# Reciprocals for heads 0 to 3 and powers for heads 4 to 15 in a two-layer attention and MoE kernel, with paired PSUM banks and split weight loads

**Profile.** One profiled execution on the slowest core, in us unless ns is written; L12 is line 12 of the kernel. 1 busy time (PEld: TensorE's weight loads), 2 busy tenths in 40 slices (PEclk: granted clock), 3 DMA queues, 4 the chain that ended last, 5 costly groups with the idle time before them and its releaser, 6 DMA issues.

```text
span 95.1 us, 1660 instructions; the slowest of 8 cores (94.1 to 95.8 us)
## 1 busy us (share of the span) xinstructions
PE 82.1 (86%) x594; PEld 70.4 (74%) x594; DVE 66.1 (69%) x198; ACT 58.1 (61%) x92; POOL 27.2 (29%) x30
## 2 busy tenths in 40 slices
PE   3999597999499589969989986999999999999920
PEld 3978496649366378739958444999999999999910
DVE  4425757598795989999999984685635636635861
ACT  0678176869996998999999951724333333333540
POOL 5006200000019999959892000029000000000000
PEclk9999999999999955555799999999999999999998
DMA  1799999999100000000000000000000000000001
GB/s 39 127 259 284 322 350 308 349 362 334 72 0 0 0 0 3 0 0 7 0 0 0 0 0 0 7 0 0 0 0 0 10 0 0 0 0 0 0 0 55
DMA packets 2949, 6.87 MB, mean 72 GB/s; under 512 B 573, under 2 KB 1725, under 8 KB 2814
## 3 DMA queue, kind: packets, MB, share of 16 engines
q1 hardware_dynamic: 2366, 6.17, 20.2%
q10 hardware_dynamic: 576, 0.60, 2.9%
HBM read 6.65 MB, written 0.13 MB: 71 GB/s over the span
## 4 chain that ended last, share of the span: by engine, by line
PE 55%; DVE 30%; ACT 6%; issue 6%; DVEq 0%; ACTq 0%
PE bank L1038 11%; PE bank L806 9%; DVE sb_w L663 8%; PE bank L1005 6%; PE bank L1007 6%; PE bank L1006 6%; PE bank L863 4%; DVE sb_product L698 3%; PE bank L955 2%; PE bank L809 2%; DVE sb_inverse L700 1%; DVE sb_kr L540 1%; DVE sb_slots L657 1%; ACT L415 1%; ACT sb_z L411 1%
## 5 line engine op out<-in xcount | busy, mean ns | idle before, releaser
L806 PE MATMUL bank<-sb_idle_high 128*128 128x256 f32 x138 | 23.4, 327 | 2.3 <-DVE sb_idle_high L520 1.6
L806 PEld LDWEIGHTS bank<-sb_idle_high 128*128 128x128 f32 x138 | 21.1, 229 | 3.5 <-DVE sb_idle_high L520 1.6
L499 ACT ACTIVATE sb_silu<-bank 128x256 f32<-128x256 f32 (+2 forms) x25 | 9.2, 374 | 18.7 <-PE bank L1007 16.8
L783 DVE TENSOR_TENSOR sb_h<-bank,sb_silu 128x256 f32<-128x256 f32 (+2 forms) x25 | 10.2, 412 | 11.5 <-PE bank L1038 9.4
L344 POOL TENSOR_TENSOR sb_gate_low<-sb_gate_raw,sb_gate_high 128x704 fp32r<-128x704 f32 (+1 forms) x8 | 12.9, 1665 | 18.0 <-DVE sb_gate_high L641 18.0
L1005 PE MATMUL bank<-sb_x_high,sb_gate_high 128*128 128x256 f32 (+1 forms) x46 | 14.8, 323 | 0.0
L1038 PE MATMUL bank<-sb_w_down,sb_h 128*128 128x128 f32 (+1 forms) x96 | 14.4, 275 | 0.0
L1007 PE MATMUL bank<-sb_x_high,sb_gate_low 128*128 128x256 f32 (+1 forms) x46 | 12.9, 280 | 0.0
L1006 PE MATMUL bank<-sb_x_low,sb_gate_high 128*128 128x256 f32 (+1 forms) x46 | 12.9, 280 | 0.0
L1038 PEld LDWEIGHTS bank<-sb_w_down,sb_h 128*128 128x128 f32 (+1 forms) x96 | 12.6, 190 | 0.1
L449 ACT ACTIVATE sb_w<-sb_w 128x1024 f32<-128x1024 f32 x8 | 8.2, 1056 | 0.9 <-DVE sb_w L663 0.5
(11 more groups left out here) (196 smaller groups left out, 135.5 us busy)
## 6 DMA issues: line engine op xcount, KB each, us to landing
sb_gate_raw<-w_gate_up SPq DMA_DIRECT2D x4, 704.0 KB, 10.7
sb_w_down<-w_down SPq DMA_DIRECT2D x1, 1536.0 KB, 16.5
sb_w_exp<-w_exp SPq DMA_DIRECT2D x1, 512.0 KB, 8.1
sb_rows<-rows ACTq DMA_DIRECT2D x1, 264.0 KB, 6.1
sb_sel_norms_raw<-sel_norms SPq DMA_DIRECT2D x1, 260.0 KB
sb_w_qkvg<-w_qkvg ACTq DMA_DIRECT2D x1, 256.0 KB, 4.7
sb_sel_lanes_raw<-sel_lanes SPq DMA_DIRECT2D x1, 256.0 KB, 6.6
sb_x<-x SPq DMA_DIRECT2D x1, 128.0 KB, 2.7
```

The lines of the kernel that those rows point to most:

```text
L499: nc.scalar.activation(silu[u % RING][0:n, lanes], gu_banks[u % 4][0:n, lanes], ACT.Silu).then_inc(s["silu"], 1)
L783: nc.vector.tensor_tensor(h[u % RING][0:n, lanes], up_of(u)[:, lanes], silu[u % RING][0:n, lanes], ALU.mult).then_inc(s["h"], 1)
L806: mm(bank[at][:, 0:SEQ], idle_high[:, 0:P], idle_high[:], start=True, stop=True)
```

**Timings so far.**

| what | value |
|---|---|
| time, median of 3 runs | 97.68 us (97.29 to 98.85) |
| the profiled execution's own time | 97.92 us |
| span of its slowest core | 95.8 us |
| mean granted TensorE clock | 0.933 of full speed |
| PE busy | 82.1 us (86%) |
| VectorE busy | 66.1 us (69%) |
| ScalarE busy | 58.1 us (61%) |
| GpSimd busy | 27.2 us (29%) |
| the chain that ended last | PE 55%, DVE 30%, ACT 6%, issue 6% |

**Computes.**

```python
# layer 0, attention
k = k * sigmoid(xn @ w_gate + b_gate)
q = elu(q) + 1.0; k = elu(k) + 1.0            # "features"
attn = einsum('btd,bsd->bts', q, k) * causal
x = layernorm(x + (attn @ v) / (sum(q * cumsum(k)) + 1e-6) @ w_proj + b_proj)
# layer 0, MoE: softmax router, best 2 of 8 experts, one 128x128 product each
x = layernorm(x + moe_0(x))
# layer 1, attention with 16 heads of width 8
sq = q2 + k2.T - 2.0 * einsum('bhqd,bhkd->bhqk', Q, K)
dist = sqrt(maximum(sq, 0.0))
W = (1e-4 + dist) ** (-2)
W = W / (1e-4 + sum(W, axis=-1))
x = layernorm(x + (G * (W @ V)) @ W_out.T + b_out)
# layer 1, MoE: best 2 of 8 experts, hidden width 352
h = silu(x @ W1.T) * (x @ W3.T)
x = layernorm(x + sum_e cw[e] * (h @ W2.T))
```

**Change tried.**

- Heads: GpSimd and VectorE now make the power of heads 0 to 3 from reciprocals; ScalarE makes that of heads 4 to 15 with Ln and Exp, the last group in two parts, one for each tile of keys. GpSimd adds the epsilon and makes both products, and two of VectorE's products become `scalar_tensor_tensor`. The groups are applied in the order 1, 2, 0, 3; the last waits for each tile of keys by itself.
- Distances: two heads share a pair of neighbouring banks and are clipped by one instruction of 1,024 columns. ScalarE clips heads 2 and 3 and takes their root first; it clipped heads 1 and 3.
- `kr` (the maximum of the gated keys and 0 in layer 0) moves from VectorE to GpSimd, ahead of GpSimd's `xb`, which now waits for `k_feat`; the memsets of `euler` and `values` move ahead of both.
- The rounded parts of experts 6 and 7 move from VectorE to ScalarE, behind its last Exp. GpSimd makes the remainders of experts 0 to 3 as soon as each is rounded, and those of 4 to 7 behind the second router's weights.
- The load of the four layer-0 projections is split: keys and gates on ScalarE's queue, queries and values on SyncE's, behind `x`.
- `BUSY` has two more products ahead of the layer-0 projections, and four ahead of each of the last two groups.

```diff
@@ -83,15 +83,16 @@
 def build(nc, dram, out_dram):
...
-        bank = [c.enter_context(nc.psum_tensor(f"bank{i}", [P, 512], F32)) for i in range(8)]
+        banks = c.enter_context(nc.psum_tensor("banks", [P, 8, 512], F32))
+        bank = [banks[:, i, :] for i in range(8)]
...
 @@ -165,7 +166,7 @@
         ROUTE = 5
         COMBINE = {8: (0,), 9: (1,), 14: (2,), 15: (3,), 20: (4,), 21: (5,), 22: (6,)}
-        BUSY = [16, 6, 6, 4, 3, 18, 7, 4, 36, 14, 0, 0, 16, 4, 4]
+        BUSY = [16, 8, 6, 4, 3, 18, 7, 4, 36, 14, 4, 4, 16, 4, 4]
         silu, h = ([sb(f"{n}{i}", [P, SEQ]) for i in range(RING)] for n in ("silu", "h"))
         y = sb("y", [P, TILES, D])
@@ -174,19 +175,19 @@
         k_bank, gate_bank, q_bank, v_bank = bank[1:5]
...
-        d_banks, vg_bank, qk_banks = bank[3:7], bank[1], bank[3:5]
+        d_banks, vg_bank, qk_banks = (banks[:, 3:5, :], banks[:, 5:7, :], banks[:, 1:3, :]), bank[7], bank[3:5]
         slot_banks, norms_bank = (bank[0], bank[1], bank[2], bank[7]), bank[5]
         SLOTS_ACT, SLOTS_DVE = (0, 2), (1, 3)
-        CLIP_ACT = (1, 3)
+        PAIRS, CLIP_ACT = HEADS // 2, (1,)
         avT_banks, av_banks = bank[3:7], (bank[1], bank[2], bank[7], bank[0])
...
-        ORDER = (0, 1, 3, 2)
-        DOWN, ROUNDED_DVE = 2, (6, 7)
+        ORDER = (1, 2, 0, 3)
+        DOWN, LOWS_BEFORE = 2, 4
         def down_of(e, t):
@@ -263,13 +264,13 @@
                 dve.wait_ge(self.chain, step(nc.vector.scalar_tensor_tensor(
                     r["den"][:], r["total"][:], MOE_EPS if self.layer else TOPK_EPS, r["best"][:], ALU.mult, ALU.add)))
-        def clipped(engine, head):
-            on_act = sum(h in CLIP_ACT for h in range(head + 1))
-            if head in CLIP_ACT:
+        def clipped(engine, pair):
+            on_act = sum(i in CLIP_ACT for i in range(pair + 1))
+            if pair in CLIP_ACT:
                 engine.wait_ge(s["u_act"], on_act)
             else:
-                engine.wait_ge(s["u"], head + 1 - on_act)
+                engine.wait_ge(s["u"], pair + 1 - on_act)
         block = c.enter_context(nc.Block())
@@ -279,6 +280,7 @@
                 sp.dma_start(to, dram[name]).then_inc(s[sem], 16)
             sp.dma_start(x[:], dram["x"].rearrange("(t p) d -> p t d", p=P)).then_inc(s["in_x"], 16)
+            load(w_qkvg[:, 2 * D:4 * D], "w_qv", "in_qv")
             load(w_proj[:], "w_proj", "in_proj")
...
@@ -309,49 +311,60 @@
             pool.memset(vp[:], 1.0).then_inc(s["set"], 1)
...
-            pool.wait_ge(s["set"], 5)
+            pool.memset(euler[:], math.e).then_inc(s["set"], 1)
+            pool.memset(values[:], 1.0).then_inc(s["set"], 1)
+            pool.wait_ge(s["kg"], 1)
+            pool.tensor_scalar(kr[:], kg[:], 0.0, None, ALU.max).then_inc(s["kr"], 1)
+            pool.wait_ge(s["k_feat"], 1)
             pool.wait_ge(s["in_x"], 16)
...
-            pool.memset(euler[:], math.e).then_inc(s["set"], 1)
...
+            def remainders(experts):
+                for e in experts:
+                    pool.wait_ge(s["w_high"], e + 1)
+                    lanes = rounded(e)
+                    pool.tensor_tensor(gate_low[:, lanes], gate_raw[:, lanes], gate_high[:, lanes].bitcast(F32), ALU.subtract
+                                       ).then_inc(s["w_low"], 1)
+            def shifted_product(pair, done):
+                heads = w[:, 2 * pair:2 * pair + 2, :]
+                pool.tensor_tensor(heads, heads, eps[:].unsqueeze(2).to_broadcast([P, 2, TILES * SEQ]), ALU.add
                                    ).then_inc(s["w_pool"], 1)
-                pool.wait_ge(s["w_pool"], 1)
-                pool.tensor_tensor(product[:, 1, :], second[:, 0, :], second[:, 1, :], ALU.mult).then_inc(s["w_pool"], 1)
+                pool.wait_ge(s["w_pool"], done + 1)
+                pool.tensor_tensor(product[:, pair, :], heads[:, 0, :], heads[:, 1, :], ALU.mult).then_inc(s["w_pool"], 1)
+            def second_pair():
                 pool.wait_ge(s["inverse"], 1)
-                pool.tensor_tensor(inverse0[:, 0, :], product[:, 0, :], first[:, 1, :], ALU.mult).then_inc(s["w_pool"], 1)
...
+                a, b = w[:, 2, :], w[:, 3, :]
+                pool.tensor_tensor(inverse0[:, 1, :], product[:, 1, :], b, ALU.mult).then_inc(s["w_pool"], 1)
+                pool.wait_ge(s["w_pool"], 5)
+                pool.tensor_tensor(b, product[:, 1, :], a, ALU.mult).then_inc(s["w_pool"], 1)
+                pool.wait_ge(s["w_pool"], 6)
+                pool.tensor_tensor(a, inverse0[:, 1, :], inverse0[:, 1, :], ALU.mult)
+                pool.tensor_tensor(b, b, b, ALU.mult).then_inc(s["w_pool"], 1)
+            remainders(range(LOWS_BEFORE))
+            pool.wait_ge(s["dist"], 1)
+            shifted_product(1, 0)
+            pool.wait_ge(s["dist"], 2)
+            shifted_product(0, 2)
+            second_pair()
             pool.wait_ge(s["shifted1"], 1)
             pool.tensor_tensor(route[1]["exps"][:], euler[:], route[1]["shifted"][:], ALU.pow).then_inc(s["exp1"], 1)
+            pool.wait_ge(s["cw"], 1)
+            remainders(range(LOWS_BEFORE, E))
         @block.scalar
...
-            act.dma_start(w_qkvg[:], dram["w_qkvg"]).then_inc(s["in_qkvg"], 16)
+            act.dma_start(w_qkvg[:, 0:2 * D], dram["w_kg"]).then_inc(s["in_kg"], 16)
             act.dma_start(rows[:], dram["rows"]).then_inc(s["in_rows"], 16)
             act.preload_act_table_set("sqrt_and_others")
@@ -437,39 +450,37 @@
                 nc.scalar.activation(slots[:, g].rearrange("p s n -> p (s n)"), slot_banks[g][:], ACT.Copy
                                      ).then_inc(s["slots_act"], 1)
-            def clip(head):
...
+            def clip(pair):
+                act.wait_ge(s["d_p"], pair + 1)
+                nc.scalar.activation(w[:, 2 * pair:2 * pair + 2, :], d_banks[pair % 3], ACT.Relu, scale=-2.0).then_inc(s["u_act"], 1)
+            def root(pair):
+                clipped(act, pair)
+                heads = w[:, 2 * pair:2 * pair + 2, :]
+                nc.scalar.activation(heads, heads, ACT.Sqrt).then_inc(s["dist"], 1)
             for g in SLOTS_ACT:
                 place(g)
-            for head in CLIP_ACT:
...
+            for pair in CLIP_ACT:
+                clip(pair)
+            for pair in (*CLIP_ACT, *(i for i in range(PAIRS) if i not in CLIP_ACT)):
+                root(pair)
+            whole = slice(0, TILES * SEQ)
+            runs = ((1, whole), (2, whole), (3, slice(0, SEQ)), (3, slice(SEQ, 2 * SEQ)))
+            def part_of(i):
+                g, lanes = runs[i]
+                return w[:, g * PER_GROUP:(g + 1) * PER_GROUP, lanes]
             def logs(i):
-                first, n = runs[i]
-                act.wait_ge(s["dist"], (first + n) // 2)
-                part = w[:, first:first + n, :]
-                nc.scalar.activation(part, part, ACT.Ln, bias=eps[:, 0:1]).then_inc(s["logd"], 1)
+                act.wait_ge(s["dist"], (runs[i][0] + 1) * PER_GROUP // 2)
+                nc.scalar.activation(part_of(i), part_of(i), ACT.Ln, bias=eps[:, 0:1]).then_inc(s["logd"], 1)
             def powers(i):
-                first, n = runs[i]
                 act.wait_ge(s["logd"], i + 1)
-                part = w[:, first:first + n, :]
-                nc.scalar.activation(part, part, ACT.Exp, scale=-2.0).then_inc(s["w"], 1)
+                nc.scalar.activation(part_of(i), part_of(i), ACT.Exp, scale=-2.0).then_inc(s["w"], 1)
             act.wait_ge(s["set"], 5)
             act.preload_act_table_set("natural_log_exp_and_others")
@@ -480,6 +491,7 @@
                     powers(i - 1)
             act.preload_act_table_set("sqrt_and_others")
+            round_weights((6, 7))
             act.wait_ge(s["oT_p"], 1)
...
@@ -536,11 +548,9 @@
                 normalise(xn, x[:, t, :], 0, t).then_inc(s["xn"], 1)
...
-            dve.wait_ge(s["kg"], 1)
-            nc.vector.tensor_scalar(kr[:], kg[:], 0.0, None, ALU.max).then_inc(s["kr"], 1)
             dve.wait_ge(s["q_exp"], 1)
-            nc.vector.tensor_scalar(qr[:], q_bank[:, 0:SEQ], col(B_Q), 0.0, ALU.add, ALU.max).then_inc(s["kr"], 1)
-            dve.wait_ge(s["kr"], 2)
+            nc.vector.tensor_scalar(qr[:], q_bank[:, 0:SEQ], col(B_Q), 0.0, ALU.add, ALU.max).then_inc(s["qr"], 1)
+            dve.wait_ge(s["qr"], 1)
             nc.vector.scalar_tensor_tensor(q_feat[:], q_exp[:], 1.0, qr[:], ALU.min, ALU.add).then_inc(s["q_feat"], 1)
...
@@ -636,10 +646,6 @@
             for t in range(TILES):
...
-            for e in ROUNDED_DVE:
-                dve.wait_ge(s[f"in_gate{e // 2}"], 16)
-                nc.vector.tensor_copy(gate_high[:, rounded(e)], gate_raw[:, rounded(e)]).then_inc(s["w_high_dve"], 1)
             dve.wait_ge(s["squares"], 1)
             nc.vector.tensor_scalar(lanes_high[:, 0, :], qk_banks[0][:, 0:SEQ], col(B_QK), None, ALU.add
@@ -657,14 +663,11 @@
                 nc.vector.tensor_copy(slots[:, g].rearrange("p s n -> p (s n)"), slot_banks[g][:]
```

(103 more changed lines are left out.)

**Forecast.** Two stretches on the path that sets the end were taken as touched, layer 0's key features and layer 1's distances and powers. Gains of 0.8 + 0.2 = 1.0 us gave 96.6 us, range 95.2 to 97.8.

**After the run.** Slower: a run takes 1.1% more time than it did.

The changed kernel took 98.85 us (98.25 to 101.31, 5 runs) beside 97.51 us (97.25 to 98.85) for the kernel before; the ratio is 1.0114, with a 95% interval from 1.0065 to 1.0164. It is slower by about 1.1 us, where 96.6 us and a range up to 97.8 had been forecast. The times are medians of all executions, while the ratios leave out those in which one half of the chip ran at a lower granted clock, so a ratio can differ from the quotient of two medians. The profiled execution took 98.25 us, with a span of 96.4 us against 95.8.

A forecast was written before the change was run, and what follows sets the result against it.

The forecast's parts named there:

- the sum: Both touched stretches together: 0.8 us from layer 0's key features plus 0.2 us from layer 1's distances and powers, 1.0 us.
- strongest way to the other side: GpSimd's remainders, 1.65 us each from 25 us on, hold back VectorE's layer-normalised tokens, costing 1.1 to 2.6 us; time near 98.7.
- Moving `kr` to GpSimd and the memset forward: Layer 0's key features: ready about 1.1 us earlier, about 1.0 left behind four fillers, net gain 0.8 us.
- two fillers: Two more filler products ahead of layer 0's projections, costing about 0.2 us by the 0.12 us spacing of six before.
- The paired clips and ScalarE's nearly full queue: Layer 1's distances: clips take about 8.0 us instead of 8.60, ScalarE nearly the limit, Ln and Exp begin about 0.5 us earlier.
- The last stage: Layer 1's group applications: TensorE's own queue decides, so the last application ends only 0.1 to 0.3 us earlier.
- two times four fillers of 0.47 us: TensorE's queue in layer 1's last applications: two times four fillers, put at 0.5 us each time.
- The split of the last group by keys: Layer 1's last application, waiting for each tile of keys by itself: expected to bring little.
- the roundings on ScalarE and the late remainders: Experts 6 and 7 are rounded in ScalarE's idle time; GpSimd's late remainders are ready before their experts.

**Why the prediction was wrong.**

- The main cause of the slower time is GpSimd's remainders of experts 0 to 3, which the change starts as soon as each expert is rounded. While one runs, it holds up two kinds of VectorE's work: the router's denominator took 1.11 us instead of 0.16, the two instructions that write x2, layer 0's normalised output, 2.79 us instead of 0.60. On the path that is +0.90 and +1.17 us. With the remainders held back until x2 was written, and nothing else changed, the kernel took 96.45 us, 1.7% under the kernel before (0.9826 of it), where the change as made took 1.0114 of it. With the early remainders put alone into the kernel before, it took 102.59 us, 1.0328 of it.
- The step that failed is that the sum put these holds at nothing. The prediction had one of them as its strongest way to the other side, x2 held up at a price of 1.1 to 2.6 us with a time near 98.7, and left it out without a reason. The measured 2.07 us lie in that price, but partly by luck: x2 cost 1.17 us, the low end, and the other 0.90 us came from the router's denominator, which the prediction did not name. It counted GpSimd's remainders from 25 us on, and the first one ran from 18.64 us, in the router. The rows of the kernel before showed such a hold (`kr` at 1.37 us, ending 0.15 us behind GpSimd's memset).
- This kind of contention is stated by the Trainium skill, "SBUF — State Buffer", section "SBUF: two separate sides": GpSimd and some VectorE operations, those in a two-port mode or, against a GpSimd instruction that reads SBUF, those with two SBUF inputs, share a port pair as an exclusive lock, held for a whole instruction. The trace agrees for the denominator, which has two SBUF inputs and was held while a remainder read SBUF (1.11 us instead of 0.16), and for the undisturbed copies from PSUM (0.55 us for two). The x2 pair is a `tensor_scalar` from SBUF to SBUF; that it ran in a two-port mode is inferred from its being held, and no row shows it.
- Moving `kr` to GpSimd and the memset forward was expected to gain 0.8 us, net of two fillers. By the medians of the cores, statistics to features shortened from 7.56 to 6.72 us, so the term was right in size there. But it had been read from core 6, where the stretch shortened by 0.49 us only: several of the fillers ahead of the projections were 0.21 us apart there, and not the 0.12 us by which the two new ones had been priced. On four of the eight cores `kr` had lost little before (0.29 to 0.77 us).
- The paired clips and ScalarE's nearly full queue were expected to bring the first Ln forward by 0.5 us; the stretch from the first clip shortened from 11.06 to 10.41 us. Right, and a little more.
- The last stage: the last application was expected to end 0.1 to 0.3 us earlier, counted from the same start of the stage. With the 0.65 us gained ahead of Ln and 0.55 us lost behind the last Exp (1.50 to 2.05 us), the stage has 0.1 us left, the low end. The mechanism was right, that two times four fillers of 0.47 us stand in TensorE's queue: without them the stretch was 1.11 us. That is 0.39 us under the kernel before. The last application then began 0.03 us ahead of the end of the last Exp, where before it began 0.38 us behind it, in a queue that had waited 0.43 us for VectorE's last square. Most of the 0.39 us is that queue. The split of the last group by keys, from which little was expected, matters only where that application would have to wait for the last Exp, so little of the gain can be its doing; no run takes it out alone.
- The prediction expected the roundings on ScalarE and the late remainders to cost nothing. From the last group moved out to the last combining it is 34.60 us before and 34.61 after: right.
- The measured stretches give -0.84 - 0.65 + 0.55 + 0.90 + 1.17 = +1.1 us. Without the two holds they would give -0.9 us, close to the forecast of -1.0 (which from 97.7 us leaves 96.7, where 96.6 was stated).

**What to carry to other kernels.**

Before work is moved forward on GpSimd, list what VectorE does in that window on the path: here two inputs from SBUF (the denominator) and `tensor_scalar` from SBUF to SBUF (x2) were held, copies from PSUM and the statistics were not. Count up to a GpSimd instruction's whole length for each held one (here 0.82 to 1.37 us of 1.40 to 1.69), and start GpSimd behind the last of them. A stall of this kind stands in no wait: look for an instruction whose duration grew at the same shape and whose end falls on the end of a GpSimd row. Fillers belong where TensorE would idle, not in a queue that has become the path: the eight ahead of the last two groups cost 0.94 us, and without them the last MoE was no slower.

**What was not expected of the hardware.**

- The x2 pair lost 2.2 us, more than the 1.65 us of one remainder, because it is two instructions and each was held by a remainder of its own. The two took 1.16 and 1.71 us instead of 0.34 each. The first ended at 27.75 us, just behind the first remainder (27.67), and the second at 29.38, just behind the second (29.30), and so on all eight cores. VectorE did get its turn between two remainders that follow each other.

```profile
L210 DVE TENSOR_SCALAR sb_x<-sb_r,sb_moments,sb_rstd x2: 1162/1434/1707, 26.6 to 27.7; 128x128 f32<-128x128 f32 x2
L330 POOL TENSOR_TENSOR sb_gate_low<-sb_gate_raw,sb_gate_high x2: 1667/1676/1686, 26.0 to 27.6; 128x704 fp32r<-128x704 f32 x2
```

- In the kernel before, `kr` was let in less readily. On core 6 it began at 9.45 us, while GpSimd's additions ran (to 9.75), and ended only at 10.82 us, behind the two memsets that follow them (the second ended at 10.67). Why x2 got its turn and `kr` did not stays open.

```profile
8.68 1.07 POOL L316 TENSOR_TENSOR sb_xb<-sb_x,sb_rows 128x128 f32<-128x128 f32 x2 [6.62 <-DMA sb_rows<-rows]
9.68 0.11 POOL L318 MEMSET sb_euler<- 128x16 f32 x1
```

- A size of two columns gives no protection: the denominator lost 0.95 us. But the pair that writes `xc`, of x2's form, began 0.28 us ahead of the end of a remainder (25.34 against 23.94 + 1.68) and took 0.62 us instead of 0.60. An estimate from the x2 rows fits this: the second instruction ended 0.08 us behind its remainder and needs 0.34 us, so it was let in about 0.26 us ahead of the end that the profile gives to GpSimd's instruction. No run tests it.
- Writing a product as `scalar_tensor_tensor` with both inputs in SBUF did not avoid the hold. It took 1.36 us beside GpSimd's square, as the `tensor_tensor` of before had (1.38 us, 0.69 us undisturbed):

```profile
48.35 1.04 POOL L350 TENSOR_TENSOR sb_w<-sb_w 128x512 f32<-128x512 f32 x1
48.58 1.36 DVE L698 SCALAR_TENSOR_TENSOR sb_inverse<-sb_product,sb_w 128x512 f32<-128x512 f32 x1
```

- In the kernel before with early remainders, TensorE idled for 2.19 us behind the stall, and the granted clock then fell to half, as TensorE's timeline and the busy times by stretch show on core 7. The eight products for the slots took 2.07 us, where they took 1.21 in the kernel before at full granted clock, which explains part of what that run cost beyond the stalls:

```profile
32.42 0.59 PE L895 MATMUL bank<-sb_lanes_high,sb_sel_lanes 32*128 32x256 f32 x4 [2.19 <-DVE sb_lanes_low L650]
...
33.58 2.07 PE L903 MATMUL bank<-sb_norms,sb_sel_norms 65*128 65x256 f32 x8
```

```profile
core 7: us, PE busy (x), PEclk, DMA share, GB/s
28.00:33.00 5.00, 2.59 (x17) 0.89 0.00 0
33.00:36.00 3.00, 3.00 (x31) 0.50 0.00 0
```
